# Four cross-attention blocks on one core: the third block's projections in other slots of one bank

**Profiler page.** How to read it: one execution, slowest core, us unless ns; L and a number is a source line. 1 busy time by engine, 2 the same in 40 slices (tenths; PEclk the granted TensorE clock), 3 DMA queues, 4 the chain that set the end, 5 groups by cost and what they waited for, 6 DMA issues and landing times.

```text
span 1577.3 us, 28655 instructions
## 1 busy us (share of the span) xinstructions
PE 1481.9 (94%) x9824; PEld 1140.7 (72%) x9824; DVE 931.0 (59%) x3314; ACT 906.0 (57%) x2807; POOL 142.0 (9%) x163
## 2 busy tenths in 40 slices
PE   7999999999999999999999999998888777999996
PEld 5766687788787877778788877786566556866664
DVE  4777723455554555445555445416999994168887
ACT  5888834434444444444444434435998895289996
POOL 2010010000000000000000000111122221022200
PEclk9999999999999999999999999999999999999999
DMA  7000103010010101001010000001000100000000
GB/s 288 1 2 2 59 5 120 1 48 15 1 62 1 62 1 47 15 1 61 1 47 16 1 1 1 1 1 54 1 2 8 41 9 7 1 1 8 22 2 15
DMA packets 10879, 40.66 MB, mean 26 GB/s; under 512 B 2416, under 2 KB 2672, under 8 KB 8688
## 3 DMA queue, kind: packets, MB, share of 16 engines
q1 hardware_dynamic: 10736, 38.82, 6.9%
HBM read 37.77 MB, written 1.05 MB: 25 GB/s over the span
## 4 chain that ended last, share of the span: by engine, by line
PE 68%; DVE 9%; ACT 9%; issue 3%; DVEq 0%; POOL 0%; POOLq 0%; ACTq 0%
PE bank L777 7%; PE bank L758 7%; PE bank L791 7%; PE bank L750 7%; PE bank L737 7%; PE bank L740 7%; ACT probs L948 6%; PE bank L706 5%; PE bank L717 5%; PE bank L766 4%; DVE probs L1201 3%; PE bank L562 3%; DVE probs L1183 3%; PE bank L549 2%; PE bank L584 2%
## 5 line engine op out<-in xcount | busy, mean ns | idle before, releaser
L948 ACT ACTIVATE probs<-probs,negmax 128x256 f32<-128x256 f32 (+1 forms) x640 | 347.3, 554 | 54.2 <-DVE negmax L1201 53.7
L1022 ACT ACTIVATE pT<-bank 128x512 f32<-128x512 f32 x128 | 76.4, 597 | 388.0 <-PE bank L766 388.0
L562 PEld LDWEIGHTS bank<-ident,probs 128*128 128x128 f32 x1536 | 170.4, 142 | 106.4 <-issue 52.1
L562 PE MATMUL bank<-ident,probs 128*128 128x128 f32 x1536 | 228.2, 282 | 19.4 <-ACT pT L956 14.9
L1334 DVE TENSOR_REDUCE stats<-bank 128x1 f32<-128x257 f32 x256 | 108.4, 425 | 212.4 <-PE bank L758 211.4
L1201 DVE CUSTOM_DVE_ANT_0 probs<-bank,mask_a 128x256 f32<-128x256 f32 (+1 forms) x384 | 174.2, 508 | 32.8 <-PE bank L549 28.1
L956 ACT ACTIVATE pT<-bank 128x512 f32<-128x512 f32 x288 | 169.8, 591 | 26.2 <-PE bank L562 25.3
L777 PE MATMUL bank<-pT,probs 128*128 128x256 f32 x512 | 132.7, 381 | 2.7 <-ACT pT L1022 2.7
L758 PE MATMUL bank<-kT,pT 128*128 128x257 f32 x512 | 132.7, 382 | 0.6 <-ACT pT L1005 0.6
L549 PE MATMUL bank<-kT,q_res 32*128 32x256 f32 (+1 forms) x1280 | 113.5, 460 | 19.7 <-DVE probs L1183 11.3
L948 ACT ACTIVATION_READ_ACCUMULATOR probs<-probs,negmax 128x1 f32 x640 | 129.3, 202 | 0.0
(11 more groups left out here) (110 smaller groups left out, 2485.4 us busy)
## 6 DMA issues: line engine op xcount, KB each, us to landing
w_m<-in_w SPq DMA_DIRECT2D x6, 1024.0 KB, 7.0
g_qkv<-in_g SPq DMA_DIRECT2D x4, 1536.0 KB, 7.6
q_res<-in_g SPq DMA_DIRECT2D x4, 1536.0 KB, 6.6
w_qkv<-in_w SPq DMA_DIRECT2D x3, 768.0 KB, 4.5
g_bv<-in_gbv SPq DMA_DIRECT2D x8, 256.0 KB, 7.2
g_o<-in_go SPq DMA_DIRECT2D x4, 512.0 KB, 3.4
q_res<-in_go SPq DMA_DIRECT2D x4, 512.0 KB, 3.5
rows<-in_rows SPq DMA_DIRECT2D x1, 1664.0 KB, 14.4
```

What stands on the lines that cost most here:

```text
L562: last = nc.tensor.transpose(out[:, n * P:(n + 1) * P], probs[:, u % PROBS, q * T + t * P:q * T + (t + 1) * P], ident[:, :])
L948: last = nc.scalar.activation(s, s, ACT.Exp, bias=negmax[:, u % PROBS, k:k + 1], scale=-1.0, accum_out=sums[:, tile % 2, q, j * c.res + r: ...
```

**Timings so far.**

| what | value |
|---|---|
| median of three runs | 1572.81 us (1572.58 to 1577.81) |
| the profiled execution's own time, its span | 1579.1 us, 1577.3 us |
| PE, DVE, ACT busy over the span | 94%, 59%, 57% |
| DVE busy in 1100:1140, 1140:1180, 1180:1220, 1220:1260, 1260:1300 (40 us each) | 37.47, 36.68, 36.51, 37.03, 37.45 us |
| ACT busy in the same five | 37.51, 35.14, 35.32, 35.77, 35.85 us |
| PE busy in the same five | 32.90, 33.54, 34.56, 32.24, 32.49 us |
| statistics behind one y add, from 1191.98 us | 0.75, 0.25 and 0.17 us |

**Reference program.**

```python
def _L2(hidden, enc, ltor_mask, cross_mask, ...):      # 16 heads of 16, H = 256
    def attention(q, k, v, mask):
        scores = einsum('bhqd,bhkd->bhqk', q, k) / sqrt(16)
        scores = scores * mask - 10000.0 * (1.0 - mask)
        return einsum('bhqk,bhkd->bhqd', softmax(scores), v)
    q, k, v = split(layernorm(hidden) @ w_qkv + b_qkv, 3)
    x = hidden + merge(attention(q, k, v, ltor_mask)) @ w_ao + b_ao
    q = layernorm(x) @ w_q + b_q
    k, v = split(enc @ w_kv + b_kv, 2)
    x = x + merge(attention(q, k, v, cross_mask)) @ w_co + b_co
    return x + gelu(layernorm(x) @ w1 + b1) @ w2 + b2
```

**Change tried.** In the third block ("mult" kinds, name "2") the uses of bank 7 move, by slot within a part of 16: q from 3 to 1, k from 6 to 4, y from 11 to 8, v from 9 to 11, the norm's rows from slot 1 of the next part to 15. VectorE adds y in slot 9 (12 before), normalises the rows in slot 12 (14 before) and adds v's bias in slot 12 (10 before). The MLP's first products wait for the last product with the mask, no longer for the last maxima, and the last slots are dealt out among its first steps a little differently. The other lines only name what was written out before.

```diff
     def y_slot(self, p):
-        return self.tile_slot(2 * p + 1) + (5 if self.kinds == "mult" else 4)
+        return self.tile_slot(2 * p + 1) + (2 if self.kinds == "mult" else 4)
     def norm_slot(self, p):
-        return self.y_slot(p) + 6
+        return self.y_slot(p) + (7 if self.kinds == "mult" else 6)
+    def rows_slot(self, p):
+        return self.after(self.y_slot(p) + 1) + (3 if self.kinds == "mult" else 2)
...
-        at = [3, 6, 9] if self.kinds == "mult" else [2, 6, 14] if len(self.loads()) == 3 else [2, 6, 14, 22, 26]
+        at = [1, 4, 11] if self.kinds == "mult" else [2, 6, 14] if len(self.loads()) == 3 else [2, 6, 14, 22, 26]
...
# TensorE, mlp
-                            for s in {1: [2, 3], 2: [4, 5, 6], 4: [7, 8, 9, 10, 11],
-                                      8: range(12, c.last_slot() - c.count + 1)}.get(f, []):
+                            for s in {1: [2, 3], 2: [4, 5, 6], 4: range(7, 13),
+                                      8: range(13, c.last_slot() - c.count + 1)}.get(f, []):
...
                             if b == 0 and f == 0 and n != 1:
-                                pe.wait_ge(sem("a_max"), end("a" + c.name, "a_max"))
+                                name = "a_masked" if c.kinds == "mult" else "a_max"
+                                pe.wait_ge(sem(name), end("a" + c.name, name))
...
# VectorE, attention
-                        if c.after(c.y_slot(p) + 1) + 2 == slot:
+                        if c.rows_slot(p) == slot:
                             norm_rows(x.norm, x.b, dst)
...
# GpSimd, behind the third block's slots
-                    if slot == c.after(c.y_slot(p) + 1) + 3:
+                    if slot == c.rows_slot(p) + 1:
                         pool.wait_ge(sem("l_z"), S[x.norm].at("l_z", 0, x.b + 1))
                         bias("o2c" if x.norm == "l22" else "m2", x.b)
```

**Predicted.** VectorE was taken to set the pace in the third block's attention; 7 us of its waits there plus 2 us at the end made 9 us saved, so 1563.5 us, range 1557 to 1571.

**After the run.** The edit hardly moved the run time (-0.29%).

Over 12 runs each the changed kernel takes 1570.47 us (1565.95 to 1573.83), the kernel before 1573.5 us (1572.58 to 1578.48). The ratio is 0.9971, with a 95% interval of 0.9958 to 0.9985: by the ratio 4.6 us faster (the two medians lie 3.0 us apart), half of what was forecast, and from other places.

What follows compares the result with a forecast made beforehand.

Steps and rivals of the forecast that it cites:

- VectorE's uneven quads cost time: Third block's attention: VectorE's extra work bunches in slots 12 to 15, 9.93 us against some 7.3 for the quad before.
- TensorE's wait ahead of the norm's rows: Slots 12 to 15 of the attention: most of 12.9 us should go; only what VectorE waits back for counts.
- The wait for the turned reciprocals: VectorE's 4.7 us wait in the attention for the sums' turned rows, claimed to stay since VectorE still leads in slot 5.
- 7 us come back in the attention: Third block: of VectorE's 12.6 us of waits, 2.8 for v and 4 of 5.1 for reciprocals return.
- 2 us at the end: MLP's first products wait 0.35 us for maxima and take 2.05 us; less standing before them should save 2 us.
- The way to a slower kernel: v's products and norm's rows delay transposes in slots 11 and 15, net 1 us per seven parts: about 1580 us; slower 0.07.

**Why the prediction was wrong.**

**Main cause.** About 9 us were forecast, 7 in the attention and 2 at the block's end; 4.6 us were measured (ratio 0.9971). The change makes two things of opposite sign. At the end of the block it takes the second half of the last y (the output projection) out of the MLP step in which TensorE also turns the norm's rows that depend on it; before, TensorE waited 4.10 us there and ran on at a lower clock, and the MLP stretch falls from 66.8 to 59.8 us. This is worth as much as the whole change: with only the last slots dealt out in the new way, which moves that half too, and all else as before, the kernel reaches 0.9953 of the time before. In the attention the change puts q (the next part's query projection) so close behind the norm's rows that TensorE waits 2.63 us in a part for ScalarE to empty the one bank that they share, and in five of six parts the granted clock falls behind that wait (0.54 over 3.7 us in one of them); a part takes 30.84 us instead of 29.87. With q one slot later the wait is 0.23 us, a part takes 27.97 us and the kernel 0.9844 of the time before.

**VectorE's uneven quads cost time (a quad is four units, masked together): right.** The quad with most extra work shrank from 9.93 to 7.95 us, and VectorE's waits for v (2.8 us) and for the exponentials (5.1 us) vanished. TensorE's wait ahead of the norm's rows fell from 12.9 to 7.9 us, where most of it was to go: 5.4 us of what is left are new, for v's addition. The wait for the turned reciprocals stayed, as said (4.7 us before, 5.9 after).

**"7 us come back in the attention": wrong; this is the step that failed.** Up to the last product with the mask the attention became 5.7 us slower, not faster; 3.9 us came back behind it, 1.8 us slower in all (242.5 to 244.3 us). The sum counted the waits that would go and had no term for TensorE's wait ahead of q, 6.0 us before, since q stands two slots behind the norm's rows in both kernels. It grew to 15.8 us. Slots are not time: before, a v product of 1.07 us, a group of scores of 1.15 us and a wait of 1.41 us passed between those two uses of the bank, besides the transposes that pass in both; after, transposes alone. The wait then passed on through TensorE's ordered queue: transposes and scores behind q came late, ScalarE idled 2.97 us and VectorE 2.71 us in a part. The quad in which this happens grew from 5.34 to 8.13 us, more than the other one lost. With q one slot later TensorE's wait is 1.4 us in all, VectorE's for scores is gone, and the attention takes 227.6 us, 14.8 us less than before, 11.4 of them up to the last product with the mask. So evening out the quads was worth more than the 7 us, once q no longer stood in the way.

**How the wait and the clock share the loss.** The traces let them be told apart, on few parts. From one q to the next 27.64 to 27.97 us pass when q stands one slot later, 29.19 us with the wait and a granted clock of 1.00 (the first part of the changed kernel, and the same 29.19 us where its MLP waits for the maxima again), and about 30.8 us where the clock falls behind the wait. That makes 1.2 to 1.5 us for the wait and 1.6 us for the clock in a part. The wait alone would have left a part below the 29.79 us of the kernel before: it took most of the gain, and the slow clock made a loss of the rest.

**"2 us at the end": right in sign, but it left out the larger part.** It was argued from the MLP's first products, which waited 0.35 us for the last maxima and ran 2.05 us; in the changed kernel they run 1.03 us. From the end of the last exponential to gelu's table load the change takes 2.0 us instead of 5.1, so what was forecast may have come from there, by one trace of each; with the wait for the maxima put back into the changed kernel (1.5 us long there) it is 2.5 us, so the wait is little of it. That kernel takes 0.9959 of the time before, the same as the change within the intervals, and the MLP stretch stays at 59.8 us. The 7.0 us came from the last y's place, which the prediction did not look at: before, y's second half and the rows made from it stood in one step. That the kernel came out faster at all was luck: the attention, where most of the gain was forecast, lost.

**The way to a slower kernel** that was named, TensorE held up in front of the transposes, is the right mechanism in the wrong slot. Ahead of v in slot 11 no wait appears; the norm's rows in slot 15 do wait for v's addition, 0.89 us in each of six parts, but that is less than the 1.7 us of waiting that they had before. It is q in slot 1 of the next part that holds the queue up.

**What is open.** Why the clock fell behind five of the six equal waits and not behind the first is not shown. The 3.9 us that the attention gains behind its last product with the mask were not split by an experiment. A second bank for q, which would need no copy to be finished first, was not tried.

**What to carry to other kernels.**

When several uses share one PSUM bank, don't space them by slots but by what the issuing engine does between them: list the queue from one use to the next, and compare it with the time until the other engine has emptied the bank, its own queue included: in the changed kernel ScalarE's copy takes 1.00 us but starts 3.4 us after the rows are turned, behind its exponentials. When work is moved to even out one engine, go round the whole ring of uses, also those whose distance looks unchanged; one slot was worth 20 us here. At the end of a stage look for a producer and the user of its result dealt into the same step: there the full latency of the chain stands bare.

**What the hardware showed that was not expected.**

A wait of TensorE can cost more than itself. After 2.6 us with 0.02 us of matmul the granted clock fell from 1.00 to 0.54 for 3.7 us, close to the lower of its two levels (1.2 GHz), and q and the v product took 2.06 and 1.77 us instead of 1.13 and 1.07: 1.63 us on top of a wait of 2.63, in one part. The length of the wait alone does not decide it: behind the first of six such waits in the same trace, 2.8 us with 0.17 us of matmul, the clock stayed at 1.00 and both products at 1.13 and 1.07 us. The Trainium skill, "TensorE: Matmul & The Clock Gate", Part 1, says that the slow clock is the default and activity releases it, and its section on oscillation tells of a kernel in which a DMA wait at every K-tile brings the slow clock back every time; here the trace agrees for five parts of six, with 0.94 to 0.97 in every 30 us of the steady attention after the change and 1.00 in each of them before it.

VectorE's maxima stretch while GpSimd adds. In the kernel before, a maximum that takes 0.41 us by itself took 1.49 us beside a GpSimd addition of 1.39 us (1196.30 to 1197.69):

```profile
1196.30 1.39 POOL L1447 TENSOR_TENSOR x_rows<-x_rows,rows 128x512 f32<-128x512 f32 x1 [2.06 <-DVE y_rows L1104]
1196.48 1.49 DVE L1201 CUSTOM_DVE_ANT_0 probs<-probs,mask_a 128x256 f32<-128x256 f32 x1
```

In the kernel after, the same addition began beside v's addition, which reads one operand from PSUM and kept its mean of 279 ns, and only the rest of it met a maximum, which took 0.92 us. The mean of the maxima in the stretch fell from 462 to 442 ns. The Trainium skill, "SBUF — State Buffer", section "Who interferes with whom", says that a VectorE instruction with two SBUF inputs contends with a GpSimd instruction that reads SBUF; the trace agrees, with these two cases.
